# Late token statistics, a bias cast, the first exponential and the one-hot products of an attention and expert kernel, re-ordered

**Profiler page.** The page is one execution under the profiler, slowest core; times in us unless marked ns, Lnnn a source line. Parts: engine busy times, 40 slices in busy tenths (PEclk is TensorE's granted clock), DMA queues, the critical chain, the costliest instruction groups (busy, mean ns, idle before and its releaser), DMA issues.

```text
span 396.1 us, 9876 instructions
## 1 busy us (share of the span) xinstructions
PE 354.0 (89%) x2614; PEld 260.0 (66%) x2615; DVE 244.2 (62%) x650; ACT 194.3 (49%) x332; POOL 229.1 (58%) x283
## 2 busy tenths in 40 slices
PE   1895998998999999889999999999999999999960
PEld 1674887877777646556766776667667766777750
DVE  3788777867676677587455555665566556655520
ACT  3577888887798320564434333434343433343320
POOL 7356997894889412316555656565646565655341
PEclk9898999989899998999999999999999999999996
DMA  6935897885894153258777777777777877899610
GB/s 195 373 58 141 215 234 213 228 238 139 230 277 151 41 200 87 55 128 141 132 133 135 126 142 131 132 126 135 135 129 126 146 134 126 130 149 123 90 23 0
DMA packets 119348, 57.92 MB, mean 146 GB/s; under 512 B 96050, under 2 KB 113980, under 8 KB 119324
## 3 DMA queue, kind: packets, MB, share of 16 engines
q1 hardware_dynamic: 111232, 47.73, 51.9%
q0 software_dynamic: 7488, 9.48, 15.5%
q10 hardware_dynamic: 604, 0.41, 0.4%
HBM read 26.78 MB, written 9.37 MB: 91 GB/s over the span
## 4 chain that ended last, share of the span: by engine, by line
PE 75%; DVE 11%; ACT 4%; issue 3%; DMA 3%; POOLq 1%; SPq 0%; POOL 0%; DVEq 0%; ACTq 0%
PE sc L1496 13%; PE sc L1498 11%; PE sc L1497 11%; PE bank L1383 7%; PE bank L1525 6%; PE bank L1522 6%; PE bank L1524 5%; PE bank L1420 3%; PE ptps L1434 2%; DMA w_hi<-n_L_xattn_in_proj_weight 2%; PE bank L1400 2%; DVE o_sb L1033 2%; ACT w_hi L650 1%; DMA out<-xn,put_now 1%; PE sc L1312 1%
## 5 line engine op out<-in xcount | busy, mean ns | idle before, releaser
L622 POOL DMA_INDIRECT out<-xn,put_now x39 | 62.7, 1608 | 73.3 <-issue 47.3
L1496 PE MATMUL sc<-w_hi,arena 128*128 x312 | 97.8, 313 | 4.9 <-DVE arena L1195 1.9
L819 ACT ACTIVATE arena<-sc,slot_score 128x352 f32<-128x352 f32 x78 | 43.2, 554 | 111.2 <-PE sc L1498 110.9
L1497 PE MATMUL sc<-w_hi,arena 128*128 x312 | 97.5, 313 | 0.0
L1498 PE MATMUL sc<-w_lo,arena 128*128 x312 | 97.5, 313 | 0.0
L1195 DVE SCALAR_TENSOR_TENSOR arena<-sc,slot_score,arena 128x352 f32<-128x352 f32 x78 | 45.4, 583 | 79.6 <-ACT arena L819 79.5
L533 POOL TENSOR_TENSOR w_lo<-stage_w,w_hi 128x1408 f16<-128x1408 f32 (+1 forms) x28 | 62.8, 2256 | 10.1 <-ACT w_hi L650 9.9
L1522 PE MATMUL bank<-w_hi,arena 128*128 x234 | 63.8, 273 | 3.1 <-DVE xn L1208 1.8
L1525 PE MATMUL bank<-w_lo,arena 128*128 x234 | 61.7, 273 | 0.0
L1524 PE MATMUL bank<-w_hi,arena 128*128 x195 | 53.2, 273 | 0.0
L1496 PEld LDWEIGHTS sc<-w_hi,arena 128*128 128x128 f16 x312 | 30.5, 98 | 28.2 <-issue 14.2
(11 more groups left out here) (218 smaller groups left out, 597.0 us busy)
## 6 DMA issues: line engine op xcount, KB each, us to landing
stage_w<-in_L_ffn_w SPq DMA_DIRECT2D x16, 704.0 KB, 5.0
stage_w<-in_L_ffn_w SPq DMA_DIRECT2D x8, 384.0 KB, 4.1
stage_w<-in_L_ffn_w SPq DMA_DIRECT2D x8, 256.0 KB, 4.5
out<-arena SPq DMA_DIRECT2D x16, 128.0 KB, 2.0
table<-xn SPq DMA_DIRECT2D x16, 128.0 KB, 2.2
arena<-in_x SPq DMA_DIRECT2D x2, 768.0 KB, 8.6
stage_w<-in_L_ffn_w SPq DMA_DIRECT2D x16, 64.0 KB, 4.3
arena<-arena SPq DMA_TRANSPOSE x52, 4.5
```

Source lines behind the costliest of these rows:

```text
L622: pool.indirect_dma_start(out=rows_out, out_offset=bass.IndirectOffsetOnAxis(ap=put_now[par][:, 0:1], axis=0), in_=y_sb[par], in_offset=No ...
L819: act.activation(sil[par].rearrange("p (c n) -> p c n", c=2)[:, c, :], h1_ps[:, c, :], ACT.Silu, scale=slot_score[par][:, 0:1]).then_inc(s ...
L1496: pe.matmul(ps[:, c, :], gT[par][:, k, :], w_hi[:, cols], start=k == 0, stop=False)
L1497: pe.matmul(ps[:, c, :], gT[par][:, KD + k, :], w_hi[:, cols], start=False, stop=False)
```

**Old kernel.**

| | before |
|---|---|
| median of 3 runs | 396.05 us (395.67 to 399.64) |
| profiled execution, its own time | 397.82 us |
| profiled execution, its span | 396.1 us |
| mean granted clock of TensorE | 0.971 |
| busy share of the span | TensorE 89%, VectorE 62%, GpSimd 58%, ScalarE 49% |

**Computes.**

```python
def block(x, ctx, abundance, w_in, b_in, w_out, b_out, gate_w, expert_bias, w1, w2, w3):
    q, k, v = (a @ w.T + b for a, w, b in zip((layernorm(x), ctx, ctx), split(w_in, 3), split(b_in, 3)))
    s = einsum('bhqd,bhkd->bhqk', heads(q), heads(k)) / sqrt(16) + log(abundance)[:, None, None, :]
    x = x + merge(softmax(s) @ heads(v)) @ w_out.T + b_out
    xf = layernorm(x).reshape(2048, 256)
    scores = softmax(xf @ gate_w.T)
    _, sel = top_k(scores + expert_bias, 2)
    routed = xf[token_idx] * top_scores_sorted[:, None]      # the tokens sorted by expert
    for e in range(8):                                       # hidden size 704
        h = silu(routed_e @ w1[e]) * (routed_e @ w3[e])
        out_e = h @ w2[e]
    return x + zeros_like(xf).at[token_idx].add(out)
```

**Change tried.** It has two parts. In the preparation, VectorE's cast of the output bias to 16 bits goes to ScalarE, and the two VectorE instructions that use it go from step 0 to the end of step 1's queries; the token statistics of tiles 8 to 15 go between the low halves of tiles 2 and 3; ScalarE takes the first tile's exponential ahead of the queries of tile 3, and the second weight piece of step 0 behind the first half of the first tile's probabilities. In the routing, the second one-hot matrix is written in two instructions (tiles 0 to 11, then 12 to 15), TensorE waits for each part by itself, and of the ten unread products ahead of the first gathered tile four stay.

```diff
@@ ScalarE, first step @@
                     .then_inc(s["woT_sb"], 1)
+                scores_exp(0)
                 queries_high(3)
                 for b in range(B):
                     values_evict(b)
+                act.wait_ge(s["bog_sb"], 1)
+                act.activation(bo16[:, :], bo_all, ACT.Copy).then_inc(s["bo_hi"], 1)
+
+            def scores_exp(tt):
+
+                act.wait_ge(s["ssub"], tt + 1)
+                act.activation(prob[tt % 2], prob[tt % 2], ACT.Exp).then_inc(s["p_exp"], 1)
@@ ScalarE, every step @@
-                if here(t, 1):
-
-                    act.wait_ge(s["ssub"], t)
-                    act.activation(prob[(t - 1) % 2], prob[(t - 1) % 2], ACT.Exp).then_inc(s["p_exp"], 1)
+                if here(t, 1) and t >= 2:
+                    scores_exp(t - 1)
                 if t > T and here(t, 3):
                     rows2_apply(t - 3)
+                if t == 1:
+                    probs_across(0, 0)
+                    piece_high(at_step[0][1])
                 for n in at_step[t][t == 0:1]:
                     piece_high(n)
-                if here(t, 1):
+                if here(t, 1) and t >= 2:
                     probs_across(t - 1, 0)
...
-                for n in at_step[t][1:]:
+                for n in at_step[t][1:] if t >= 1 else []:
                     piece_high(n)
@@ VectorE, every step @@
                 if t == 0:
+                    first_stats(8)
+                    first_stats(9)
                     queries_low(2)
+                    first_stats(10)
+                    first_stats(11)
                     tokens_low(3)
-                    dve.wait_ge(s["bog_sb"], 1)
-                    link(dve.tensor_copy(bo16[:, :], bo_all))
-                    link(dve.scalar_tensor_tensor(out=bo_rest, in0=bo16[:, :], scalar=low_rows[:, 0:1], in1=bo_all,
-                                                  op0=ALU.mult, op1=ALU.add))
-                    dve.tensor_copy(bo16[:, :], bo_rest).then_inc(s["bo_s"], 1)
-                    for n in range(8, 12):
+                    for n in range(12, T):
                         first_stats(n)
                     queries_low(3)
-                    for n in range(12, T):
-                        first_stats(n)
                     first_moments(*LN_GROUPS[3])
                 elif here(t, -3):
                     queries_low(t + 3)
                 if t == 1:
                     tokens_low(5)
+                    dve.wait_ge(s["bo_hi"], 1)
+                    link(dve.scalar_tensor_tensor(out=bo_rest, in0=bo16[:, :], scalar=low_rows[:, 0:1], in1=bo_all,
+                                                  op0=ALU.mult, op1=ALU.add))
+                    dve.tensor_copy(bo16[:, :], bo_rest).then_inc(s["bo_s"], 1)
@@ VectorE, routing @@
-            def one_hot_b(i):
-
-                dve.tensor_tensor(oneh_b[:, i], iota_rep[:, :, :], pb[:, None, i * T:(i + 1) * T].broadcast_to([P, P, T]),
-                                  ALU.is_equal).then_inc(s["oneh_ready"], 1)
+            def one_hot_b(i, a, b):
+
+                dve.tensor_tensor(oneh_b[:, i, :, a:b], iota_rep[:, :, a:b],
+                                  pb[:, None, i * T + a:i * T + b].broadcast_to([P, P, b - a]), ALU.is_equal)\
+                    .then_inc(s["oneh_ready"], 1)
...
-            one_hot_b(0)
-            one_hot_b(1)
+            one_hot_b(0, 0, T)
+            one_hot_b(1, 0, T - 4)
+            one_hot_b(1, T - 4, T)
@@ TensorE, routing @@
-                if n % T == 0:
-                    pe.wait_ge(s["oneh_ready"], 2 + n // T)
+                if n in (0, T, 2 * T - 4):
+                    pe.wait_ge(s["oneh_ready"], {0: 2, T: 3}.get(n, 4))
...
-            pe.wait_ge(s["oneh_ready"], 4)
+            pe.wait_ge(s["oneh_ready"], 5)
...
-            keep_clock(10)
+            keep_clock(4)
             pe.wait_ge(gathered[0], 16)
```

More of the change, by code:

```diff
@@ L244, in xattn_moe @@
             o_ps o_recip o_norm ot_ps ot_sb attn_ps x2_ready ln2_stats ln2_mv ln2_ve ln2_rstd ln2_shift xn2_ready
-            gate_mean gate_mid gate_hi gate_cols wog_ps wog_sb boT_sb bog_ps bog_sb irs gate_x logit_sb whi wlo wlo_last iota_rep_s
+            gate_mean gate_mid gate_hi gate_cols bo_hi wog_ps wog_sb boT_sb bog_ps bog_sb irs gate_x logit_sb whi wlo wlo_last iota_rep_s
             route exp_in exp_out silu_table scores_in selected prefix_ps oneh_ready slots_ps get_ready put_ready experts_ready
```

**Estimate beforehand.** The prediction took the pipeline's entry, limited by VectorE's list, and the wait for the first gathered tile as what matters. It summed 1.2 + 1.0 - 0.2 = 2.0 us, hence 394.0 us, range 392.3 to 396.6.

**After the run.** The edit cost 1.2% of the run time.

| | before | after |
|---|---|---|
| median, first measurement, 4 runs each | 395.86 us (395.48 to 399.64) | 402.06 us (401.01 to 403.43) |
| ratio, 95% interval | | 1.0116 (1.0067 to 1.0165) |
| median, measured again | 399.50 us (394.21 to 404.50, 25 runs) | 399.55 us (396.54 to 404.28, 10 runs) |
| ratio, 95% interval | | 1.0029 (0.9979 to 1.0080) |
| span of the profiled execution | 396.1 us | 399.3 us |

The change made the kernel slower in the first measurement and no different in the second; in neither did it bring the forecast gain. The second shows how widely the kernel before scatters by itself. The ratios are of the fast runs alone, those within 1.5% of a kernel's fastest, and are not quotients of the medians, which take in every run.

A forecast was written before the change was run, and what follows sets the result against it.

The forecast's parts named there:

- The entry starts sooner, but GpSimd's scaling of tile 6 holds it: Entry: step 1 begins some 3 us earlier, but tile 6's transposition only moves from 38.82 to about 37.6, gaining 1.2 us.
- The steps behind it carry the gain on: After tile 6's transposition: the chain over TensorE, VectorE and ScalarE should carry on the 1.2 us gain.
- The first expert tile starts 1.0 us sooner: Routing: with four unread products TensorE is free before the gathered tile lands, gaining up to 1.0 us.
- Of this, 0.2 us go to the clock: Routing: with six fewer unread products the clock may rise later, so 0.2 us is taken off.
- The split of the one-hots brings nothing: Routing: splitting the one-hots gains nothing, as the products already follow each other without a gap.
- The way to the other side: Routing: 24 products at low clock, some 3.5 us; step 1: bias's second cast caught, up to 2.85 us; about 398 us.
- The range: Whole kernel: 392.3 to 396.6 us; chances 0.06 faster by over 1%, 0.89 within 1%, 0.05 slower by over 1%.

**Why the prediction was wrong.**

The forecast was 2.0 us faster, as 1.2 us in the entry and 1.0 us in the routing less 0.2 us for the clock. The kernel came out at 402.06 us against 395.86, a ratio of 1.0116 (1.0067 to 1.0165), and at 399.55 against 399.50 when measured again, 1.0029 (0.9979 to 1.0080). The main cause that no gain came is TensorE's clock: the change moves its work in the entry earlier but not what ends its last wait there, so two waits of 2.5 and 2.1 us run together into one of 3.95, and it works at the lower of the clock's two levels, 1.2 of 2.4 GHz, for some 7 us afterwards. With 14 unread products put into that one wait the whole change took 395.99 us, on the chip where it took 399.55 us without them: 3.56 us, from products that do no work. From tile 4's transposition to the first residual sum, the entry took 14.77 us before, 16.28 us with the change and 13.51 us with the change and its wait filled.

- *The entry starts sooner, but GpSimd's scaling of tile 6 holds it.* This was right. TensorE waited 3.95 us for that scaling. The transposition came at 36.57 us in place of 38.82; 1.2 us of this was there already at tile 2's queries, ahead of what the change moves (22.37 us and 23.60), behind a low clock at 17 to 22 us that the profile before has and the one after has not, so 1.0 us is the change's, near the 1.2 that were put down for it.
- *The steps behind it carry the gain on.* This is the step that failed. A clock term stood in the routing only; in the entry the forecast named GpSimd as what ends the wait and put nothing down for the clock behind it. But in place of waits of 2.50 and 2.09 us, with work between them, TensorE had one of 3.95, the granted clock over the 7 us that follow was 0.51 (0.88 before), the 16 products behind the transposition took 3.47 us in place of 1.97, and the first residual sum came 0.28 us later. With the wait filled, the clock there was 1.00, the products took 1.87 us and the sum came 2.8 us sooner behind the transposition. The old entry has a low clock too, at 34 to 39 us and, in the kernel with the routing's edits alone, at 32 to 40, but the two lengths differ by 0.04 us in time: 14.77 and 14.81 us from tile 4's transposition to the first residual sum. On that stretch the change gains 1.3 us with the clock kept, about the 1.2 that were forecast, and loses 1.5 us without.
- *The first expert tile starts 1.0 us sooner.* This was right, at 15.12 - 14.14 = 1.0 us between the 24 unread products ahead of the one-hots and that tile. *Of this, 0.2 us go to the clock.* This term was mis-sized: all of the gain went. In two kernels that have the 14 products in the entry and differ in the routing's ten or four alone, the first tile started 0.96 us sooner, and VectorE began on it no sooner at all, at a granted clock of 0.80 against 1.00. The third tile then started 19.00 and 18.94 us behind the one-hot products. Over eight profiled kernels the fourth tile starts 24.63 to 26.49 us behind the one-hot products with four and 24.50 to 26.07 us with ten. Not all of it is the first tile's clock: after the change the third tile waits 2.63 us for a transfer, where before it waited 1.93 us for VectorE, and a second low clock follows, at 173 to 177 us.
- *The split of the one-hots brings nothing.* No trace contradicts this: VectorE's one-hots took 2.42 us in three parts and 2.35 us in two, and the products on TensorE still follow each other without a gap. Two kernels with the changed entry, its wait filled, and ten products in the routing differ in the split alone: with it the ratio to the kernel before was 0.9942 (0.9900 to 0.9984), without it, on another chip, 0.9978 (0.9944 to 1.0011), so no effect is shown.
- *The way to the other side*, the first expert tile wholly at the low clock and the bias's second cast caught behind a GpSimd piece, was not it. Some of that tile's products ran slow, and the cast took 0.30 us. It did name a loss to the clock, but at the first expert tile, and the one that the filled wait gives back is in the entry.
- *The range*, 392.3 to 396.6 us. Three times of the kernel before were known then, 395.67 to 399.64 us; in 25 later runs the same kernel took 394.21 to 404.50 us. The profiled execution of the kernel after has low clocks at 67 and 173 us that the one before has not, and a kernel with the old entry has the one at 67 us too, so that one is not the change's doing; a low clock at 172 us comes in that kernel as well, which has four unread products too. How much of the first 6.2 us was such chance, and how much a difference between chips, stays open; the 3.56 us of the filled wait (3.0 us if the three runs over 403 us are left out) were measured on one chip, with runs of 393.40 to 396.97 us against 396.54 to 404.28, and on another chip the same products took the entry's change alone from 400.20 to 396.32 us. Of the 3.56 us, 2.8 are read from the entry; the rest isn't traced to a place.

The Trainium skill, TensorE: Matmul & The Clock Gate, Part 1, says that the throttled clock is the default and that "activity releases the throttle", and that the monitor runs by itself and doesn't start anew with a kernel, so that one kernel sees different numbers of slow products from run to run. The traces agree with both: 0.51 against 1.00 with the wait empty or filled, and a low stretch at 67 us that comes in one execution of the same instructions and not in another (8.3 us between two residual sums there, and 6.8).

Late weight loads, from the weight piece that the change moves, were the other candidate. ScalarE waited 1.6 us for them after the change and 0.0 us before, and about the thirteenth residual sum this cost some 1.0 us of the profiled execution. It is not the main cause: with the wait in the entry filled, ScalarE still waited 0.9 us, and the kernel ran 3.56 us faster; and in the profile of the whole change measured again it waited 0.0 us. Whether the kernel before would gain from a filled wait too wasn't tried, so how much of the 0.9918 (0.9881 to 0.9955) of the filled whole change against it is the change's isn't shown.

**What to carry to other kernels.**

When a change takes work out from ahead of a wait, and what ends the wait stays, look first at what the clock does with the longer wait: here waits of 2.5 and 2.1 us became one of 3.95, and the low clock behind it cost 2.8 us. Unread products in such a wait, which end before it does, are worth a try: 14 of them took 3.56 us off this kernel. When unread products are taken out, follow the gain past the first place that starts sooner: here 1.0 us at the first expert tile was nothing by the fourth. And where one kernel's runs spread by 10 us, three times of it are no ground for a narrow range.

**What the runs showed of the hardware.**

- Filling one wait halved the scatter: the kernel with the entry's change alone took 397.41 to 405.27 us in 10 runs, and 393.06 to 396.98 us with 14 products in its one long wait; the whole change took 396.54 to 404.28 us and 393.40 to 396.97 us.
- What a low clock costs depends on what it falls on. In the entry before the change, one at 32 to 40 us and one at 34 to 39 us left 14.81 and 14.77 us from tile 4's transposition to the first residual sum; in the changed entry it was 16.28 us with one at 36 to 44 us, and 13.51 us with none.
- Ten unread products did not always end a low clock: in one profiled kernel they took 3.31 us, with a low clock at 152 to 157 us, in another 4.44 us, with one at 153 to 160 us.
- The first of VectorE's two casts of 264 columns to 16 bits took 2.37 us before, beside a GpSimd weight piece of 1408 columns. The second, of the same shape, took 0.30 us before, with GpSimd idle, and 0.30 us after the change, at 34.57 us, while GpSimd was at a power of 8 columns (33.55 to 35.22 us): not every GpSimd instruction holds such a cast up.
